# Edge shares and row numbers in PSUM, register loads placed early, a landing wait every sixteen gathers

## The diff under test

GpSimd waits before gather 16, 32, ..., 160 until the gathers of the item before have landed. The fifteen register loads move from behind the first chunk of shares to the place where their words are made. Each chunk of shares is also written to PSUM over the totals that it came from, and items 0 to 78 take their shares from there; items 79 to 87 still take them from SBUF. The row numbers are copied to PSUM once, and the compares inside the loop read them there.

```diff
--- before.py
+++ after.py
@@ -63,6 +63,7 @@
     SLOTS = 16
     BANKS = (0, 1, 2, 3, 7)
     SB = 4
+    BURST = 16
     SHARES = [(0, 1), (1, 2)] + [(c, c + 2) for c in range(2, CC, 2)]
     SHARE_AT = {CB * c0: n for n, (c0, _) in enumerate(SHARES)}
     SHARE_BY = {max(CB // 2 * c0 - 4, 0): n for n, (c0, _) in enumerate(SHARES) if n}
@@ -505,6 +506,8 @@
                     pool.wait_ge(s("e_done"), 1)
                 if k == NM:
                     pool.wait_ge(s("ex_in"), 32 * NX)
+                if k % BURST == 0 and k:
+                    pool.wait_ge(landed[sem_of[k // 2 - 1]], 32 * turn_of[k // 2 - 1])
                 if k % 2 == 0 and held_by[k // 2] is not None:
                     pool.wait_ge(s("pe_item"), held_by[k // 2] + 1)
                 if k % 2 == 0 and turn_of[k // 2] > 1:
@@ -1182,6 +1185,7 @@
                 link(v.scalar_tensor_tensor(out=wword[:, :], in0=wword[:, :], scalar=16.0, in1=by_word[:, j, :], op0=ALU.mult,
                                             op1=ALU.add))
             link(v.tensor_copy(wword_i[:, :], wword[:, :]))
+            words = [v.value_load(wword_i[0:1, n:n + 1], min_val=0, max_val=1 << 24) for n in range(NWORD)]
             v.tensor_copy(srcx[:, 0:NM], ecol[:, 0, 0:NM])
             link(v.tensor_copy(hi[:, :, :], ecol[:, 0:2, :]))
             link(v.tensor_single_scalar(hi[:, :, :], hi[:, :, :], 7, op=ALU.arith_shift_right))
@@ -1296,11 +1300,11 @@
                 link(v.scalar_tensor_tensor(out=sc2, in0=lead[:, :], scalar=carried[:, 0:1], in1=sc2, op0=ALU.mult, op1=last_op))
                 link(v.scalar_tensor_tensor(out=sc2, in0=trail[:, :], scalar=carried[:, 1:2], in1=sc2, op0=ALU.mult, op1=last_op))
 
-            def places(m):
+            def places(m, numbers=iota_row[:, :]):
 
                 c0, c1 = SB * m, min(SB * m + SB, NCX)
                 v.tensor_tensor(S[:, c0 % (2 * SB):c0 % (2 * SB) + c1 - c0, :],
-                                iota_row[:, :].unsqueeze(1).to_broadcast([P, c1 - c0, P]),
+                                numbers.unsqueeze(1).to_broadcast([P, c1 - c0, P]),
                                 dloc[:, c0:c1].unsqueeze(2).to_broadcast([P, c1 - c0, P]), ALU.is_equal)
 
             over_segments(e_b, ALU.max, ALU.max, 1)
@@ -1312,7 +1316,10 @@
             v.tensor_scalar(sc2, sc2, 1e-10, None, ALU.add).then_inc(s("total_done"), 1)
             v.wait_ge(s("p_raw"), 3)
             v.wait_ge(s("pe_p"), 4)
-            totals = ps[:, 4:7, :].rearrange("p b n -> p (b n)")[:, 0:EB].rearrange("p (b c h) -> p c b h", b=CB, c=CC)
+            of_totals = ps[:, 4:7, :].rearrange("p b n -> p (b n)")
+            totals = of_totals[:, 0:EB].rearrange("p (b c h) -> p c b h", b=CB, c=CC)
+            iota_ps = of_totals[:, EB:EB + P]
+            v.tensor_copy(iota_ps, iota_row[:, :])
 
             def share(n):
 
@@ -1320,12 +1327,11 @@
                 r = sc1[:, 0:(c1 - c0) * CB * H].rearrange("p (c b h) -> p c b h", b=CB, h=H)
                 w = p_c[:, CB * c0:CB * c1, :].rearrange("p (c b) h -> p c b h", b=CB)
                 link(v.reciprocal(r, totals[:, c0:c1, :, :]))
+                v.tensor_tensor(totals[:, c0:c1, :, :], w, r, ALU.mult)
                 link(v.tensor_tensor(w, w, r, ALU.mult))
                 v.nop().then_inc(s("p_done"), 1)
 
             share(0)
-
-            words = [v.value_load(wword_i[0:1, n:n + 1], min_val=0, max_val=1 << 24) for n in range(NWORD)]
 
             def add_item(i):
 
@@ -1347,10 +1353,15 @@
                         v.wait_ge(s("ex_in"), 32 * NX)
                         dx2 = dloc[:, NM:NCX].rearrange("p (w u) -> p w u", u=2)
                         link(v.tensor_tensor(dx2, dx2, shift[:, :].unsqueeze(2).to_broadcast([P, NX, 2]), ALU.subtract))
-                    places(i // 2)
+                    places(i // 2, iota_ps)
                 v.wait_ge(landed[sem_of[i]], 32 * turn_of[i])
                 rows = slot_pair(i)[:, :, 0:HV * HD].rearrange("p u (h d) -> p u h d", d=HD)
-                v.tensor_tensor(rows, rows, p_c[:, 2 * i:2 * i + 2, 0:HV].unsqueeze(3).to_broadcast([P, 2, HV, HD]), ALU.mult
+                if i < NG:
+                    c, b = 2 * i // CB, 2 * i % CB
+                    w = totals[:, c, b:b + 2, 0:HV]
+                else:
+                    w = p_c[:, 2 * i:2 * i + 2, 0:HV]
+                v.tensor_tensor(rows, rows, w.unsqueeze(3).to_broadcast([P, 2, HV, HD]), ALU.mult
                                 ).then_inc(s("dve_msg"), 1)
                 if i >= 2:
                     add_item(i - 2)
```

## The program it belongs to

```python
h = (x @ W.T).reshape(n, h_, d_)                     # n=1250, 8 heads of 64
h_src = h[src]
e = jax.nn.leaky_relu(e_src + e_dst, NEG_SLOPE)
e = e * (1.0 + et_emb[edge_type])
e = e * edge_weight[:, None]
e_max = jnp.zeros((n, h_), x.dtype).at[dst].max(e)
e = jnp.exp(e - e_max[dst])
e_sum = jnp.zeros((n, h_), x.dtype).at[dst].add(e)
alpha = e / (e_sum[dst] + 1e-10)
msg = h_src * alpha[:, :, None]
out = jnp.zeros((n, h_, d_), x.dtype).at[dst].add(msg).reshape(n, h_ * d_)
```

## Where the time went without the edit

| | before |
|---|---|
| median of 3 runs | 837.63 us (837.23 to 839.54) |
| the profiled execution's own time | 842.54 us |
| its span | 840.7 us |
| TensorE busy | 646.8 us (77%) |
| DVE busy | 497.1 us (59%) |
| ScalarE busy | 233.1 us (28%) |
| GpSimd busy | 307.1 us (37%) |
| first and last gather start | 142.15 and 400.09 us |

### Profiler output for the unedited kernel

The page is one execution under the profiler, slowest core; times in us unless marked ns, Lnnn a source line. Parts: engine busy times, 40 slices in busy tenths (PEclk is TensorE's granted clock), DMA queues, the critical chain, the costliest instruction groups (busy, mean ns, idle before and its releaser), DMA issues.

```text
span 840.7 us, 9476 instructions
## 1 busy us (share of the span) xinstructions
PE 646.8 (77%) x3122; PEld 306.0 (36%) x3122; DVE 497.1 (59%) x925; ACT 233.1 (28%) x555; POOL 307.1 (37%) x290
## 2 busy tenths in 40 slices
PE   2879996226999767687309999999999998898740
PEld 2646664112333222232108654433333332232210
DVE  1978888756999766676897575533333322232206
ACT  1355565033543433344137312110111111010100
POOL 1000001787888777777642002211222121211210
PEclk9989999557999999989665799999999999998975
DMA  8305753668588666786152003898999999999418
GB/s 241 97 19 152 191 155 89 181 177 247 164 284 311 178 184 179 220 306 190 36 225 100 26 1 132 329 345 322 408 407 410 412 413 405 410 397 363 141 60 326
DMA packets 69137, 194.02 MB, mean 231 GB/s; under 512 B 15495, under 2 KB 16625, under 8 KB 69090
## 3 DMA queue, kind: packets, MB, share of 16 engines
q1 hardware_dynamic: 37172, 99.80, 32.9%
q0 software_dynamic: 19440, 56.41, 21.8%
q10 hardware_dynamic: 12478, 37.23, 11.5%
HBM read 184.04 MB, written 16.58 MB: 239 GB/s over the span
## 4 chain that ended last, share of the span: by engine, by line
PE 41%; POOL 18%; DMA 18%; DVE 10%; issue 7%; ACT 2%; ACTq 2%; SPq 1%; POOLq 0%; DVEq 0%
PE ps L1023 12%; POOL ring L512 8%; POOL nxb L512 5%; PE ps L1036 5%; DMA arena<-in_L_ffn_W_dram 5%; PE ps L782 4%; POOL xT L512 4%; PE ps L957 3%; PE ps L1019 3%; DMA arena<-edge_keys 3%; PE ps L918 3%; DMA edge<-in_L_ffn_W_dram 2%; DMA ring<-h_rows,srcx 2%; PE ps L854 2%; PE ps L963 2%
## 5 line engine op out<-in xcount | busy, mean ns | idle before, releaser
L512 POOL DMA_INDIRECT nxb<-h_rows,srcx x50 | 58.4, 1168 | 152.5 <-DMA h_rows<-ring 137.5
L1571 DVE TENSOR_TENSOR nxb<-ps,nxb 128x256 f32<-128x256 f32 (+1 forms) x33 | 14.0, 424 | 162.1 <-ACT nxb L738 101.1
L545 POOL DMA_INDIRECT y_rows<-nxb,slot_tab x32 | 33.4, 1043 | 204.5 <-ACT nxb L741 204.5
L512 POOL DMA_INDIRECT ring<-h_rows,srcx x74 | 90.1, 1217 | 22.5 <-issue 19.2
L918 PE MATMUL ps<-ring,edge 128*128 128x512 f32 x148 | 70.8, 618 | 28.2 <-DVE ring L1353 18.0
L1023 PE MATMUL ps<-arena,nxb 128*64 128x512 f32 x352 | 82.4, 611 | 0.0
L918 PE MATMUL ps<-nxb,edge 128*128 128x512 f32 x100 | 50.7, 648 | 24.6 <-DVE nxb L1353 11.7
L782 PE MATMUL ps<-ident,nxb 128*128 128x128 f32 (+1 forms) x248 | 50.3, 323 | 23.1 <-ACT nxb L685 20.1
L782 PEld LDWEIGHTS ps<-ident,nxb 128*128 128x128 f32 (+1 forms) x248 | 38.8, 206 | 71.9 <-issue 65.5
L1036 PE MATMUL ps<-arena,nxb 128*64 128x512 f32 x260 | 63.9, 604 | 0.9 <-DVE nxb L1574 0.9
L1337 DVE TENSOR_TENSOR xn<-ps,xn 128x512 f32 x88 | 60.1, 683 | 5.4 <-PE ps L918 5.4
(11 more groups left out here) (288 smaller groups left out, 1095.0 us busy)
## 6 DMA issues: line engine op xcount, KB each, us to landing
arena<-in_L_ffn_W_dram SPq DMA_DIRECT2D x47, 1024.0 KB, 9.5
arena<-in_L_ffn_W_dram ACTq DMA_DIRECT2D x29, 1024.0 KB, 10.2
edge<-in_L_ffn_W_dram SPq DMA_DIRECT2D x20, 1024.0 KB, 9.8
arena<-edge_keys SPq DMA_DIRECT2D x22, 320.0 KB
ring<-y_rows SPq DMA_DIRECT2D x9, 512.0 KB, 5.3
ring<-edge_keys SPq DMA_DIRECT2D x10, 320.0 KB
h_rows<-ring SPq DMA_DIRECT2D x10, 256.0 KB, 2.6
nx_rows<-nxb SPq DMA_DIRECT2D x10, 256.0 KB, 2.0
```

The costliest lines, as they stand in the source:

```text
L512: pool.indirect_dma_start(out=slot(k), out_offset=None, in_=h_d[:, :], in_offset=bass.IndirectOffsetOnAxis(ap=srcx[:, k:k + 1], axis=0)).t ...
L545: pool.indirect_dma_start(out=y_d[:, :], out_offset=bass.IndirectOffsetOnAxis(ap=at, axis=0), in_=yo[:, u, :], in_offset=None, bounds_chec ...
```

## Measured

Slower: a run takes 2.0% more time than it did.

The changed kernel took 854.37 us in the median of 10 runs (845.61 to 857.84), the kernel before 837.17 us in the median of 10 (834.34 to 842.49). The ratio is 1.0195, with a 95% interval of 1.0159 to 1.023: about 2% slower. The forecast was 842 us, in a range of 832 to 849: right that it gets slower, far too small in the amount. The profiled execution took 856.2 us, with a span of 854.4 us where the one before had 840.7.

A forecast was written before the change was run, and what follows sets the result against it. The prediction took the kernel to be bound by the rate at which GpSimd issues gathers. Its terms, -25 + 25 + 6 = +6 us, less one or two, gave 842 us, range 832 to 849.

The forecast's parts named there:

- the stops: At ten places GpSimd waits until its latest gather has landed: about 2.5 us each, 25 us in all.
- nearly all stalls of GpSimd: Gathers held by DVE share products from SBUF, some 26 us from 194 to 372 us; PSUM removes about 25 us.
- the early register loads: Fifteen loads on DVE, moved early, delay tables, score selection, h rows and the first gather by about 6 us.
- one or two microseconds: Taken off the +6 us sum, since GpSimd's first wait for landing falls among long scans that stalled it anyway.
- GpSimd's additions at the loop's end: 12 us of additions on GpSimd at the end of the loop, holding up DVE, stay after the change.
- The strongest way to the other side: Early register loads are absorbed by later waits, and GpSimd's waits for landing cost only 2 us each: about 832 us.

## Review

### Why the forecast had the right sign and far too small an amount

**The main cause of the slowdown is that GpSimd stops ten times until the gathers it has just started have landed.** The kernel took 854.4 us with the full change and 816.6 us with these ten waits taken out: 37.8 us. In the trace of the full change the ten gaps sum to 40.05 us, where ten ordinary gaps of 0.30 us are 3.0. The waits alone, added to the kernel before, made it 32.0 us slower. What costs is that GpSimd lets everything that it has started land before it goes on: with the same ten waits each set on gathers started eight gathers earlier, the kernel took 817.8 us.

**The forecast put the stops at 2.5 us each, 25 us in all. This is the step that failed:** the mechanism was right, the size was off by 12 us (37 measured), as much as the whole miss between 842 and 854.4 us. The forecast took the median time from issue to landing, 3.9 us, less the 1.25 us after which the next gather would have started. Seven of the stops came near to that, with 2.6 to 3.1 us over an ordinary gap, 2.8 in the mean. The other three cost 4.8, 4.9 and 7.7 us; they make up about 10 of the 12 us. They fell among other transfers: small parameters issued from 188 us on, 2.5 MB of x issued at 231 us, 3 MB of expert weights issued at 359.3 us. The profile before had shown such landings: its gathers took 3.7 us in the median between 275 and 350 us, but 7.3 us between 356 and 362 us, right behind the same weights. While GpSimd only went on issuing, it never stood a microsecond for them, and with a stop behind them they are paid. In the kernel with the stops alone, the stop that had met the reload of x came at another moment, and GpSimd stood 2.70 us instead of 5.17. For a stop, the landing time to use is the one at its place, not the median.

The Trainium skill, page "DMA: Bandwidth & Descriptors", section "Anatomy of one DMA — SWDGE (gpsimd) path", says that a transfer has a fixed cost of about 2 us, most of it the receipt of the last write, before its semaphore counts. By its formula an estimate for 256 KB is 2.6 us; the traces show 3.2 to 3.5 us from issue to landing at best and 3.7 to 3.9 in the median, so the measured numbers are to be used. The same page, section "Queues, rings and completion order", says that the transfer engines take turns between the queues that have work. The trace agrees: in the three long gaps, of 5.13 to 7.95 us, both the gathers' queue (1.03, 1.17 and 0.56 MB) and SyncE's (0.33, 0.25 and 2.45 MB) moved data.

**The forecast expected nearly all stalls of GpSimd to go, about 25 us. This held.** Shares and numbers in PSUM alone brought the kernel from 839.5 to 812.5 us, by 26.9. The gathers into the three large buffers kept GpSimd busy for 195.7 us before and for 168.3 after the full change. A gather that started together with a product of two SBUF sources took 1.77 us, one beside the same product with its shares in PSUM 0.95. Both products took 0.95 us themselves, so DVE lost nothing by reading PSUM. DVE did not limit the kernel as a whole, though it was busy 96% of the stretch from 194 to 278 us before: over the whole kernel its busy time rose from 497.1 to 500.1 us with the full change, and the kernel with the PSUM part alone was still 26.9 us faster. The Trainium skill, page "SBUF — State Buffer", section "SBUF: two separate sides", states that DVE and GpSimd have one pair of ports in common, which one instruction holds to its end while the other engine's stands still, and that a DVE operation with two SBUF inputs is part of this only against a GpSimd operation that reads SBUF. The trace agrees: the gather, which takes its row numbers from SBUF, lost 0.82 us when it started together with such a product.

**The forecast let the early register loads cost about 6 us. The sign held, the size was 4.1 us** (1.8 to 6.5). With the loads alone placed early, DVE stood for 9.54 us at 40.6 us, and the operation that had waited 3.63 us for ScalarE started 5.1 us later (54.90 instead of 49.80 us), near the 6 of the forecast. Of this 3.75 us reached the first gather; what took up the rest is not shown. Early, the loads lie on the chain that leads to the first gather; behind the first chunk of shares they were hidden: without them there, the first product started 5.75 us earlier, and the kernel gained nothing by it, since GpSimd and not DVE set the pace.

**The forecast took off one or two microseconds because the first stop falls among scans that stall GpSimd anyway. This was wrong:** the first stop cost 2.85 us of idle time, and the gather behind it was then held to 2.77 us by a scan all the same. The gathers into the three large buffers kept GpSimd busy for 168.3 us with the stops and 167.9 without, so the stops saved no stalls.

**The forecast said that GpSimd's additions at the loop's end would still hold up DVE. They do:** a share product took 13.08 us at 415.91 us, beside ten additions on GpSimd of 12.22 us together, as one had taken 13.06 us before. It is one of the last nine items, whose shares still come from SBUF.

Taken one after the other, the steps from the kernel before to the full change measured -26.9 us (PSUM), +4.1 (early loads) and +37.8 (stops), +15.0 in all. They lead from one to the other, so they have to add up and confirm nothing by it; that the medians of the full change and of the kernel before differ by 17.2 us comes from the kernel before, which had 839.45 us beside the experiments and 837.17 beside the full change. Each part added to the kernel before by itself gives -26.9 + 4.1 + 32.0 = +9.2 us: the stops cost 5.8 us more in the changed kernel than alone. 3.7 of these stand in the gaps (37.0 against 33.3 us over ordinary ones); the rest is no more than the scatter between runs, in which the kernel before varied from 832.6 to 845.8 us. Beside the stops, the forecast's other terms were off by 2 us or less each: 1.9 too little gained by PSUM, 1.9 too much for the loads, one or two taken off without reason.

The strongest way to the other side that the forecast named, early loads that cost nothing and stops of 2 us, came true in neither half.

### What to carry to other kernels

A wait that makes the pace-setting engine stand for its own newest transfer costs the latency of that transfer at its place, beside whatever else is being moved, less the time to the next issue; set on a transfer eight gathers older, the same wait was free here. An operand moved from SBUF to PSUM can speed up a loop without speeding up the operation: it freed GpSimd's gathers, and 27 us were saved on an engine that the edit doesn't name. Before a fixed cost is moved, look at whether anything waits for it in the old place and in the new one: 9.5 us of register loads were hidden in the old place and cost 4 us in the new one.

### What the runs showed of the hardware

A register load on DVE costs some 0.64 us (DVE stood 9.53 to 9.68 us for fifteen), in either place, and the page of the profile doesn't count it as busy: it appears only as idle time, put down to "issue" in some traces and to a gather into another buffer in others. A wait whose semaphore had been reached long before added nothing that can be seen to the 0.30 us between two gathers. And gathers issued every 1.26 us without a pause did not land later for it in the median (3.8 us without stops, 3.7 with them), so nothing in these runs shows that the queue of gathers has to be drained.
